# RWKV-7 block: the transposed copy of T made on VectorE instead of TensorE

### What is the reference?

```python
def step(S, inp):
    rt, wt, kt, vt, at, bt = inp
    sa = jnp.einsum('bhij,bhj->bhi', S, at)
    S = S * wt[:, :, None, :] + sa[:, :, :, None] * bt[:, :, None, :] + vt[:, :, :, None] * kt[:, :, None, :]
    yt = jnp.einsum('bhij,bhj->bhi', S, rt)
    return (S, yt)
_, y = jax.lax.scan(step, S0, (rs, ws, ks, vs, as_, bs))
```

### What was edited?

TensorE no longer forms the transposed T at levels 0 to 4. At levels 1 to 4 `t_times_x` has 16 of its 32 products, and VectorE writes `t[:, :, 1]` from `t[:, :, 0]` with one transpose of 32 x 32 blocks; up to level 4 T is nonzero only within such diagonal blocks. X is formed and copied in 32 columns of 64 at these levels. At level 0, T's transpose is the identity with the masked scores copied into it, and T is its block transpose: the 16 products with the identity and two additions are gone. Level 5 keeps its products.

```diff
+TURNED = range(1, B_LEVELS - 1)
...
         def lt_times_t(pe, l):
             pe.wait_ge(n.lt_ready, l + 1)
-            if l > 0:
-                pe.wait_ge(n.t_ready, max(2 * l, 3))
+            pe.wait_ge(n.t_ready, max(2 * l, 3))
             for at in range(MATS):
                 for b in corners:
-                    rhs = block_ident[b] if l == 0 else t[b, at, 0]
-                    last = nc.tensor.matmul(ps_x[b, at], lt[b, l, at], rhs, start=True, stop=True)
+                    if l in TURNED:
+                        last = nc.tensor.matmul(ps_x[b, at, 0:HALF // 2], lt[b, l, at], own_half(t[b, at, 0], 1 << l, 0),
+                                                start=True, stop=True)
+                    else:
+                        last = nc.tensor.matmul(ps_x[b, at], lt[b, l, at], t[b, at, 0], start=True, stop=True)
...
         def t_times_x(pe, l):
-            h = 1 << l
             pe.wait_ge(n.x_in_sb, l)
             pe.wait_ge(n.t_ready, 2 * l + 1)
             for at in range(MATS):
                 for b in corners:
-                    nc.tensor.matmul(ps_dt[b, at, 0], t[b, at, 1], own_half(x_sb[b, at], h, 0), start=True, stop=True)
-                for b in corners:
-                    last = nc.tensor.matmul(ps_dt[b, at, 1], x_sb[b, at], own_half(t[b, at, 1], h, 1), start=True,
-                                            stop=True)
+                    last = nc.tensor.matmul(ps_dt[b, at, 0], t[b, at, 1], x_sb[b, at, 0:HALF // 2], start=True, stop=True)
+                if l not in TURNED:
+                    for b in corners:
+                        last = nc.tensor.matmul(ps_dt[b, at, 1], x_sb[b, at], own_half(t[b, at, 1], 1 << l, 1), start=True,
+                                                stop=True)
...
             values_pe(pe)
-            lt_times_t(pe, 0)
             bonus_pe(pe)
...
             for l in range(1, B_LEVELS):
-                act.wait_ge(n.x_ready, l + 1)
-                nc.scalar.activation(x_sb[:], ps_x, ACT.Copy).then_inc(n.x_in_sb, 1)
+                act.wait_ge(n.x_ready, l)
+                wide = HALF // 2 if l in TURNED else HALF
+                nc.scalar.activation(x_sb[:, :, 0:wide], ps_x[:, :, 0:wide], ACT.Copy).then_inc(n.x_in_sb, 1)
...
-                nc.vector.tensor_tensor(second(lt[:, l]), part(0, 0), keep.to_broadcast([P, MATS, nb, h]), ALU.mult
-                                        ).then_inc(n.lt_ready, 1)
+                if l == 0:
+                    dve.wait_ge(n.t_clear, 1)
+                    nc.vector.copy_predicated(second(t[:, :, 1]), bits.to_broadcast([P, MATS, nb, h]), part(0, 0)
+                                              ).then_inc(n.lt_ready, 1)
+                else:
+                    nc.vector.tensor_tensor(second(lt[:, l]), part(0, 0), keep.to_broadcast([P, MATS, nb, h]), ALU.mult
+                                            ).then_inc(n.lt_ready, 1)
...
-                    nc.vector.tensor_tensor(own, grown, own, ALU.add).then_inc(n.t_ready, 1)
+                    if r == 1 and l in TURNED:
+                        dve.wait_ge(n.t_ready, 2 * l + 2)
+                        nc.vector.transpose(t[:, :, 1], t[:, :, 0]).then_inc(n.t_ready, 1)
+                    else:
+                        nc.vector.tensor_tensor(own, grown, own, ALU.add).then_inc(n.t_ready, 1)
...
+            nc.vector.tensor_copy(t[:, :, 1], ident).then_inc(n.t_clear, 1)
             dve.wait_ge(n.diag_ready, 1)
...
             dve.wait_ge(n.lt_ready, 1)
-            nc.vector.tensor_tensor(t[:, :, 1], lt[:, 0], ident, ALU.add).then_inc(n.t_ready, 1)
-            dve.wait_ge(n.x_ready, 1)
-            nc.vector.tensor_tensor(t[:, :, 0], ps_x, ident, ALU.add).then_inc(n.t_ready, 2)
+            nc.vector.transpose(t[:, :, 0], t[:, :, 1]).then_inc(n.t_ready, 3)
```

More of the change, by code:

```diff
@@ L2615, in rwkv7 @@
         n = s.names("g_clear first_scaled rows_scaled cols_scaled g_step colg_ready final_ready diag_ready diag_done sc_ready "
-                    "lt_ready sc_done x_ready x_in_sb dt_ready t_ready corner_in_sb cross_in_sb uf_ready bg_ready bg_in_sb "
+                    "lt_ready sc_done x_ready x_in_sb dt_ready t_ready t_clear corner_in_sb cross_in_sb uf_ready bg_ready bg_in_sb "
                     "e0_ready e0_in_sb d0_ready d0_in_sb z_ready z_in_sb e1_ready e1_in_sb d1_ready d1_in_sb y_ready")
@@ L2967, in core_act @@
             front.loras()
-            act.wait_ge(n.x_ready, LEVELS)
+            act.wait_ge(n.x_ready, B_LEVELS)
             nc.scalar.activation(x_sb[upper], ps_x[upper], ACT.Copy).then_inc(n.x_in_sb, 1)
```

### Where does the old version spend its time?

The page is one execution under the profiler, slowest core; times in us unless marked ns, Lnnn a source line. Parts: engine busy times, 40 slices in busy tenths (PEclk is TensorE's granted clock), DMA queues, the critical chain, the costliest instruction groups (busy, mean ns, idle before and its releaser), DMA issues. The chain is left out here.

```text
span 6015.6 us, 123712 instructions
## 1 busy us (share of the span) xinstructions
PE 5320.9 (88%) x52428; PEld 3517.7 (58%) x52428; DVE 3373.6 (56%) x4652; ACT 2733.7 (45%) x5057; POOL 2236.8 (37%) x1391
## 2 busy tenths in 40 slices
PE   6888699855899599999999999998999987889999
PEld 4777466543666267676676766765444355554444
DVE  5555445334554388888888888885222166662221
ACT  3222454444444455666656566564111166661111
POOL 4555100001000077777777777774222200002222
PEclk8999799977899799999999999998999988889999
DMA  0000000000000000000000000001111100011111
GB/s 28 2 2 3 31 1 1 17 0 30 1 1 1 17 26 21 22 18 24 19 19 25 18 25 19 18 26 75 46 39 39 37 1 0 0 74 46 40 39 46
DMA packets 60902, 134.88 MB, mean 22 GB/s; under 512 B 12055, under 2 KB 25623, under 8 KB 59131
## 3 DMA queue, kind: packets, MB, share of 16 engines
q1 hardware_dynamic: 60410, 127.73, 6.4%
HBM read 125.20 MB, written 2.50 MB: 21 GB/s over the span
## 5 line engine op out<-in xcount | busy, mean ns | idle before, releaser
L607 PE MATMUL ps<-moe_xn_all,moe_w 128*128 128x512 f32 x1792 | 810.5, 595 | 0.0
L720 DVE TENSOR_TENSOR moe_h<-moe_silu,ps 128x512 f32<-128x512 f32 x224 | 154.1, 688 | 936.0 <-ACT moe_silu L662 929.0
L607 PEld LDWEIGHTS ps<-moe_xn_all,moe_w 128*128 128x128 f32 x1792 | 341.2, 191 | 424.1 <-issue 423.5
L1818 DVE SCALAR_TENSOR_TENSOR kda_cv<-kda_pre,kda_w_front,kda_cv 128x1024 f32<-128x1024 f32 x298 | 586.5, 1969 | 4.2 <-ACT kda_cv L1738 1.7
L662 ACT ACTIVATE moe_silu<-ps 128x512 f32<-128x512 f32 x224 | 133.8, 597 | 986.6 <-PE ps L607 986.5
L563 POOL TENSOR_TENSOR moe_h<-moe_h,moe_cb 128x512 f32<-128x512 f32 x176 | 233.9, 1329 | 696.1 <-DVE moe_h L720 696.1
L2021 POOL TENSOR_TENSOR kda_g<-kda_g,kda_f 128x512 f32<-128x512 f32 x225 | 478.7, 2128 | 15.0
L617 PE MATMUL ps<-moe_h,moe_w 128*128 128x512 f32 x896 | 420.4, 592 | 0.0
L1700 PE MATMUL ps<-kda_xn_all,kda_w_front 128*128 128x512 f32 x808 | 372.9, 605 | 27.2 <-DMA kda_w_front<-in_Kw 24.9
L2050 POOL TENSOR_TENSOR kda_cols<-kda_col,kda_g 128x512 f32<-128x512 f32 x192 | 381.8, 1988 | 17.1 <-POOL kda_f L2027 1.7
L2118 PE MATMUL ps<-kda_x_sb,kda_t 64*64 64x32 f32 x5120 | 310.2, 220 | 41.2 <-ACT kda_x_sb L2197 41.2
(11 more groups left out here) (503 smaller groups left out, 12211.5 us busy)
## 6 DMA issues: line engine op xcount, KB each, us to landing
kda_col<-kda_beta SPq DMA_DIRECT2D x34, 512.0 KB, 3.9
moe_w<-in_Mw SPq DMA_DIRECT2D x6, 2816.0 KB, 20.1
moe_cb<-kda_beta SPq DMA_DIRECT2D x64, 256.0 KB, 3.1
kda_w_front<-in_Kw SPq DMA_DIRECT2D x34, 455.0 KB, 4.2
moe_cb<-kda_beta SPq DMA_DIRECT2D x32, 224.0 KB, 2.9
kda_w_out<-in_Kw SPq DMA_DIRECT2D x32, 192.5 KB, 2.4
moe_cb<-kda_beta SPq DMA_DIRECT2D x32, 192.0 KB, 2.8
moe_cb<-kda_beta SPq DMA_DIRECT2D x32, 160.0 KB, 2.6
```

Source lines behind the costliest of these rows:

```text
L607: last = nc.tensor.matmul(ps_gu[u % 2][r], w13[:, k, i, r], n.xn[:, k, cols(c)], start=k == 0, stop=k == KD - 1)
L1818: ins = nc.vector.scalar_tensor_tensor(cv[i % 2][:], pre[i % 2][:, :, j:j + SEQ], w_vec(w, K_CONV + i * CONV + j), cv[i % 2][:], ALU.mult, ...
```

### What were the times without the change?

| what | value |
|---|---|
| median of three timed executions | 6007.23 us |
| the profiled execution, its own time | 6017.39 us |
| its span in the trace | 6015.6 us |
| mean granted clock of TensorE | 0.935 |
| TensorE (PE) busy | 5320.9 us (88%) |
| VectorE (DVE) busy | 3373.6 us (56%) |
| last `t_times_x` of the RWKV block begins at | 601.3 us |
| VectorE waits for RWKV's scores (L3049), 28 times | 21.7 us |
| VectorE waits for `t_times_x` (L3081), 26 times | 20.3 us |
| TensorE waits for VectorE's T (L2783), 32 times | 25.2 us |

### What did the forecast say?

TensorE and VectorE were taken to bound the RWKV level loop in turns. Per sequence 0.9 + 2.0 + 1.3 - 1.6 = 2.6 us, times 8 about 21 us, gave 5986 us, range 5972 to 6001 us.

### What happened to the run time?

New time over old: 0.9982, so close to no change.

The kernel with the change took 5998.51 us (median of 22 executions, 5990.91 to 6004.95), the kernel before 6008.19 us (22 executions on the same chip, 6001.35 to 6015.59). The ratio is 0.9982, with a 95% interval of 0.9976 to 0.9989: 11 us faster (7 to 14 us), about half of the 21 us that were forecast. The two profiled executions lie further apart, 6015.6 and 5998.6 us of span; the profiled execution of before (6017.39 us) is slower than any of its 22 timed ones, so the traces are used for where time went, and the timed runs for how much.

The account below looks back on a forecast made before the run.

Parts of the forecast that it names:

- Level 0: Level loop, level 0: TensorE loses 32 identity instructions, level 1's scores come earlier, VectorE loses one addition; 0.9 us per sequence gained.
- VectorE's wait for the second products: Levels 1 to 4: half the instructions go; of 2.5 us waiting per sequence about 2.0 us can go.
- The price of a transpose: Levels 1 to 4, VectorE: 0.69 us for half of 0.76 us, plus 0.4 us wait, four times: 1.6 us per sequence lost.
- VectorE's wait for the scores: Level loop: of 2.7 us per sequence, about 1.3 us shrink, since VectorE stays busy longer while scores are made.
- The limit by GpSimd: Level loop: GpSimd's last columns, at 240.09 us for 1.46 us, allow the loop to close up by only about 3 us.
- The other side: Levels 1 to 4: transposes at 2 us each, 2.4 us net loss per sequence, about 6026 us; slower by over 0.2%: 0.06.

### Why was the prediction right or wrong?

The direction and the range held (5972 to 6001 us, measured 5998.5 us), the size did not: 21 us were forecast, 11 us came. The main cause of what was measured is level 0. With the change made at level 0 alone the kernel ran at 0.9980 of its time (0.9972 to 0.9989), 12 us faster; made at levels 1 to 4 alone it ran at 1.0005 (0.9996 to 1.0013), no gain; made whole, 0.9982 (0.9976 to 0.9989).

Step by step:

- Level 0. Forecast: 0.9 us per sequence, 7 us in all, because TensorE drops 32 instructions and VectorE was waiting for the scores behind them. The mechanism is right and the size too small: the masks of level 1 began 5.70 us after the loop's start (a sequence's first masked copy) instead of 6.87, 1.17 us earlier, and level 0 alone was worth 12 us (7 to 17). VectorE also loses two additions and a wait (8.8, 5.5 and 2.4 us) for a transpose of 5.8 us. The update of level 1 came 1.6 us earlier; 0.45 us of that was not part of the forecast's mechanism and is luck: a small VectorE operation (128x2, in the mixing of the inputs) that took 0.72 us before and 0.27 us after.
- VectorE's wait for the second products (`t_times_x`). Forecast: 16 of 20.3 us go. Measured: 18.4 go, 1.9 stay. Right.
- The price of a transpose. Forecast: as a plain pass over 512 elements, 0.69 us, so 12.8 us more in all. Measured: 0.711 us each, 22.8 us and 4.7 us idle in front of them, for 32 additions that took 0.34 us each in VectorE's sequence, 10.9 us: 16.6 us more. Nearly right; the second wait was priced low.
- VectorE's wait for the scores. Forecast: 10 us of it shrink, because VectorE stays busy longer while the scores are made. Measured: 1.8 us in the whole change (21.7 to 19.9 us), and with levels 1 to 4 alone it grew by 10.5 us, to 32.2 us. This step failed. The scores of a level come behind its update and its first products; with the second products shorter, VectorE reaches this wait sooner, and the scores don't come sooner. The saving was counted once as the products' wait and once as the scores'. The scores were also slower where TensorE's clock was low: 62 of their instructions took 2.03 us at 1.2 GHz in the changed kernel, for 1.13 us at 2.4 GHz before. How much of the failure is the clock's share was not isolated.
- The limit by GpSimd. Forecast: its last scaled columns, which the last scores need, allow the loop to close up by only about 3 us per sequence. The limit is real and was not reached by the whole change, where the loop closed up by 2.0 us. In 12 sequences of four of the other changed kernels the last scores started 0.10 to 0.11 us after these columns, that is as soon as they were there.
- What was left out. VectorE's mixes took 97.9 us for 88.8 in the trace of the whole change, 9.1 us more, but some 6 us of that lie behind the update of level 4, where VectorE doesn't set the pace. Alone, a mix takes 0.47 us. Of the changed kernel's mixes in the loop over nine tenths of whose time GpSimd was working, the mean is 1.28 us. TensorE's clock was left out too.
- The other side. A transpose of 2 us was to add 6.6 us per sequence; by the prediction's own terms it is 6.8 us (four times 1.31 us more than the 1.6 us). Nothing hangs on it, as the transposes took 0.711 us.

Levels 1 to 4 can be added up on VectorE, from the update of level 1 to that of level 4, in the 8 sequences of one trace each; three of a sequence's four transposes lie in this stretch:

| VectorE, us | before | whole change | levels 1 to 4 alone |
|---|---|---|---|
| waits for products | 15.9 | 1.9 | 3.5 |
| waits for scores | 10.7 | 9.2 | 21.1 |
| additions to T and transposes | 16.1 | 28.5 | 28.4 |
| mixes | 50.5 | 53.8 | 42.8 |
| masks | 34.3 | 33.0 | 33.2 |
| sum | 127.4 | 126.4 | 129.1 |

15.5 us of waiting went with the whole change, and 12.4 us of work on T and 3.3 us of slower mixes came in its place. Such a sum always closes, as an engine's work and waits fill its time: it says where the time went, and not that VectorE alone is the cause. Per sequence the stretch took 15.9 us before and 15.8 us after.

TensorE's products were not worthless: put back as unused ones into the changed kernel, they made it 9 us slower (0.9997 for 0.9982, with some 7 us of uncertainty). The change at levels 1 to 4 trades them for VectorE work, and a lower clock, of about the same worth.

The strongest rival of VectorE's work as the cause is the clock, and the runs leave it a share. From 72 to 620 us the granted clock, a mean of stretches at 2.4 and at 1.2 GHz, fell from 0.92 to 0.87 with the change; TensorE waited more in front of the first products (25.2 to 37.4 us). The fall lies in levels 1 to 4: from the update of level 1 to that of level 4 the clock was 0.92 before, 0.70 with the whole change, 0.69 with levels 1 to 4 alone and 0.89 with level 0 alone. With the whole change the sequences with 0.78 there took 15.2 to 15.5 us, those with 0.58 to 0.59 took 16.4 to 16.8 us. With X in 64 columns again the clock there was 0.86 and the stretch 1.0 us shorter. With the transposes cut to one matrix in eight it was 1.1 us shorter, at 0.76. So VectorE's work cost time within these levels, and TensorE's clock probably did too; these are single traces, and no run separates the two. Neither gain reached the kernel's time (0.9984 and 0.9982, for 0.9982).

Why it did not is seen behind level 4. The sequential part starts when TensorE has come through level 5 and what follows it, 8.14 us after the first projection behind level 5's products in all but one of 80 sequences; VectorE's last update is not on this path. From the update of level 4 to that start the sequence took 13.3 us at its best. Two things made it longer. A stretch at 1.2 GHz in level 5 made it 14.7 to 15.0 us in two of eight sequences of the whole change and three of the kernel before; with X in 64 columns one fell there in six of eight. And when the update of level 4 came earlier than about 25 us after the loop's start, GpSimd's last columns, ready at some 26.8 us, held the last scores: four of eight sequences with the small transposes, four with X in 64 columns. With these two the mean was 15.3 and 14.8 us, for 13.7 in the whole change. Taking 3.4 us from GpSimd in the whole change made the last level 0.7 us shorter and the kernel no faster, as neither the columns nor VectorE's last level held it there.

What stays open is what puts a stretch at 1.2 GHz into level 5 in one sequence and not in the next, and what small transposes or a wide X would be worth with GpSimd's columns earlier.

The Trainium skill, "Vector Engine (DVE) Microarchitecture Reference", section 3.8, says that the 32 x 32 transpose is pipelined to one element per cycle per lane. The trace agrees: 0.711 us for 512 columns of four-byte data, beside 0.69 us for a plain operation of that shape.

### What carries over to other kernels?

Removing work is worth something only where its engine's end is waited for and nothing else ends just behind it: look at the second-latest input of each wait before taking the wait as the gain, and don't count two waits on one chain as two gains. Look at the granted clock of the changed stretch by itself too: the mean over the block (0.87) hid a fall to 0.70. Try the parts of a change alone; here the small part, which took 16 products and two additions out of a place where VectorE was waiting, was all of it. A VectorE operation with two SBUF inputs takes longer beside GpSimd, so moving such work in time changes its length, both ways.

### What did the runs show of the hardware?

A VectorE operation of 128x256 with two SBUF inputs (the mix) took 0.47 us when GpSimd was idle and 1.28 us on average while it worked, up to 1.57 us (trace of the whole change); the additions with one input in PSUM stayed at 0.40 to 0.43 us and the transposes of 128x512 at 0.71 to 0.73 us throughout. The Trainium skill, "SBUF — State Buffer", section "SBUF: two separate sides", says that VectorE operations with two SBUF inputs and GpSimd operations that read SBUF exclude each other from a shared pair of ports. The trace agrees for the mixes, which stretch, and for the additions and transposes, which don't.

A copy with a broadcast input (the identity into T's transpose, 128x512), started beside GpSimd, took 1.78 us on average. No run shows it without GpSimd. It fell into VectorE's idle time at the start of a sequence and cost nothing: from the last addition of a sequence to the next one's first masked copy it was 4.37 us with it and 4.35 us before.
